# Degrees from a spare row of the adjacency products, single combines, gate sums on ScalarE, and a reordered front

## The diff under test

The front: TensorE's counting waits for two constants instead of all; the place fields of the edge records are written first for 48 columns, then come the ranks of the first units, then the other columns and the group table; the ranks' products wait for `last` alone; the taking of the group table moves behind the first two prepared attention tiles; the first product of `v` waits for it. Unused record slots are filled with -1024 instead of -1.

The adjacency: the one-hot rows 126 and 127 are filled with ones, so that row 127 of both matrices holds the sums over each source block; the number rows are made earlier, by VectorE.

The nodes: that row goes to memory and comes back as 100 rows, and two small products with a marker matrix give both degrees, in place of sums by VectorE and GpSimd. It is loaded ahead of x's own rows, of which two tiles come first. All tiles are combined singly instead of in pairs. The roots of the weighted degrees are taken first, and spread during the last gate turns. ScalarE sums each turned tile's columns while it moves it, and the gate's product has one column instead of 125 per tile. The expert's bias is loaded ahead of its matrix.

```diff
-            positions.count_groups(nc, dve, g)
-            positions.record_places(nc, dve, c)
-            positions.ranks(nc, dve, c, range(len(UNITS) - 1))
+            positions.record_places(nc, dve, c, slice(0, SECTION))
+            positions.ranks(nc, dve, c, range(FIRST_UNITS))
+            positions.record_places(nc, dve, c, slice(SECTION, EP))
+            positions.count_groups(nc, dve, g)
+            positions.ranks(nc, dve, c, range(FIRST_UNITS, len(UNITS) - 1))
...
     def count(self, pe, g):
-        pe.wait_ge(s["made"], MADE)
+        pe.wait_ge(s["made"], 2)
...
-        pe.wait_ge(s["past_made"], QUARTERS + 1)
+        pe.wait_ge(s["lasted"], 1)
...
-            positions.take_table(nc, dve, c, g)
             dve.wait_ge(s["weights"], 16 * 17)
...
             prepare(0, 0)
             prepare(1, 1)
+            positions.take_table(nc, dve, c, g)
+            v.tensor_tensor(b2, b2, beta[:], ALU.add).then_inc(s["tabled"], 1)
...
# adjacency
-            nc.gpsimd.tensor_copy(rows_h[:], g.iota[:, 0:P]).then_inc(numbered, 1)
-            nc.gpsimd.tensor_scalar(columns_h[:], g.iota[:], -float(CENTRE), None, ALU.add).then_inc(numbered, 1)
+            nc.gpsimd.memset(row[:, :, 0, :, MARKED:], 1.0).then_inc(numbered, 1)
...
-                v.tensor_tensor(rows[0], pairs(rows_h[:], P), field(j, 0, P), ALU.is_equal).then_inc(marked, 1)
+                v.tensor_tensor(rows[0][:, :, 0:MARKED // 2], pairs(g.rows_h[:, 0:MARKED], MARKED), field(j, 0, MARKED), ALU.is_equal).then_inc(marked, 1)
...
# nodes, sync
+            spare_row = arena[P - 1:P, 0:2 * T * DST].rearrange("p (x n) -> p x n", n=DST)[:, :, 0:NODES]
+            sp.dma_start(g.degree_rows.unsqueeze(0), spare_row).then_inc(s["rows_out"], 16)
+            sp.wait_ge(s["rows_out"], 16)
+            sp.dma_start(parts, g.degree_rows.rearrange("(m b) (t j) -> (b t) m j", m=2, j=NT)).then_inc(s["parts_in"], 16)
+            for name, tiles in (("own_first", slice(0, FIRST_T)), ("own_in", slice(FIRST_T, T))):
+                for cut in ROW_CUTS:
+                    sp.dma_start(g.x[cut, tiles], own[cut, tiles]).then_inc(s[name], 16)
...
# nodes, scalar
+                for k in range(KD):
+                    part = slice(k * NT, (k + 1) * NT)
+                    last = nc.scalar.activation(h[:, t, part], turn_bank(("gate", t))[:, part], ACT.Copy,
+                                                accum_out=column_sums[:, k, t:t + 1])
...
# nodes, vector
+            dve.wait_ge(s["degrees"], 1)
+            c.link(v.tensor_scalar(in_degree[r, :], banks[r, 3, T:2 * T], 1.0, None, ALU.max))
+            c.link(v.reciprocal(in_degree[r, :], in_degree[r, :]))
+            inverse_root()
+            dve.wait_ge(s["own_first"], 32)
...
-                combine_pair(t)
-            combine(T - 2)
-            combine(T - 1)
-            inverse_root()
+                combine(t)
...
+            dve.wait_ge(s["moved_out"], TURN["gate", T - 1] + 1)
+            v.reduce_sum(column_sum[:], column_sums[:], AX_X).then_inc(s["column_summed"], 1)
             dve.wait_ge(s["gate_done"], 1)
...
# nodes, tensor
+            def degrees():
+                pe.wait_ge(s["of_tile_made"], 1)
+                pe.wait_ge(s["parts_in"], 16)
+                for n in range(2):
+                    last = pe.matmul(banks[r, 3, n * T:(n + 1) * T], parts[:, n, :], of_tile, start=True, stop=True)
+                last.then_inc(s["degrees"], 1)
...
             for t in range(T - A_LAG, T):
+                if t == T - 1:
+                    spread_roots()
                 gate_turn(t)
-                gate(t - 1)
-            gate(T - 1)
+            pe.wait_ge(s["column_summed"], 1)
+            for k in range(KD):
+                last = pe.matmul(banks[0:EXPERTS_0, 7, 0:1], gate_t[:, k, :], column_sum[:, k:k + 1], start=(k == 0), stop=(k == KD - 1))
+            last.then_inc(s["gate_done"], 1)
```

More of the change, by code:

```diff
@@ L75 @@
 UNITS = [(0, 0, 1), (0, 1, BANKS)] + [(n, 0, min(BANKS, BLOCKS - n * BANKS)) for n in range(1, -(-BLOCKS // BANKS))]
+FIRST_UNITS = sum(n == 0 for n, _, _ in UNITS)
 MADE = 19
@@ L84 @@
 SLOT_TILES = (2 * NODES + EXPERTS * (P - 1)) // P
+NOWHERE = -1024.0
+MARKED = P - 2
 class Steps:
@@ L483, in bases @@
                         ALU.subtract).then_inc(s["base_made"], 1)
-        c.link(v.tensor_tensor(self.last, self.ps_first, self.groups, ALU.add))
+        v.tensor_tensor(self.last, self.ps_first, self.groups, ALU.add).then_inc(s["lasted"], 1)
+        dve.wait_ge(s["lasted"], 1)
     def count_groups(self, nc, dve, g):
@@ L784, in dots @@
                     c.settle()
+            c.step(v.tensor_copy(g.rows_h, g.iota[:, 0:P]))
+            c.step(v.tensor_scalar(g.columns_h, g.iota[:], -float(CENTRE), None, ALU.add))
             dve.wait_ge(s["q_ready"], T)
@@ L999, in project @@
                 for name, ps in (("q", ps_a), ("k", ps_b), ("v", ps_c)):
+                    if t == 0 and name == "v":
+                        pe.wait_ge(s["tabled"], 1)
                     pe.wait_ge(s[name + "_out"], t + 1)
@@ L1432, in nodes @@
         sums = m.sb("sums", [P, 2 * DST])
-        in_sum = sums[:].rearrange("p (m n) -> p m n", m=2)
+        parts = sums[0:T * T, 0:2 * NT].rearrange("p (m n) -> p m n", m=2)
+        of_tile = sums[0:T * T, 2 * NT:2 * NT + T]
         conv = sums[:, 0:T * GCN].rearrange("p (t n) -> p t n", t=T)
@@ L1556, in ec_normal, with gate_sums @@
                                      scale=n1.rstd(t)).then_inc(s["ec_normed"], 1)
+            def gate_sums(t):
+                act.wait_ge(s["turned_out"], TURN["gate", t] + 1)
+                for k in range(KD):
+                    part = slice(k * NT, (k + 1) * NT)
+                    last = nc.scalar.activation(h[:, t, part], turn_bank(("gate", t))[:, part], ACT.Copy,
+                                                accum_out=column_sums[:, k, t:t + 1])
+                last.then_inc(s["moved_out"], 1)
             for t in range(T):
@@ L1560, in _ @@
                 if t:
-                    evacuate(("gate", t - 1), h[:, t - 1, 0:KD * NT], turn_bank(("gate", t - 1))[:, 0:KD * NT])
-            evacuate(("gate", T - 1), h[:, T - 1, 0:KD * NT], turn_bank(("gate", T - 1))[:, 0:KD * NT])
+                    gate_sums(t - 1)
+            gate_sums(T - 1)
             act.wait_ge(s["shifted_ready"], 1)
@@ L1619, in _, with inverse_root @@
             c = Steps(dve, s["chain"])
[L1620 to L1630, removed]
+            v.reduce_sum(of_tile, g.ident[0:T * T, 0:T * T].rearrange("p (b t) -> p t b", t=T), AX_X).then_inc(s["of_tile_made"], 1)
+            def inverse_root():
+                c.link(v.tensor_scalar(degree[r, :], banks[r, 3, 0:T], 1.0, None, ALU.add))
+                c.link(v.tensor_scalar(positive[r, :], degree[r, :], 0.0, None, ALU.is_gt))
+                c.link(v.tensor_tensor(degree[r, :], degree[r, :], positive[r, :], ALU.mult))
+                c.link(v.tensor_tensor(degree[r, :], degree[r, :], positive[r, :], ALU.subtract))
+                c.link(v.tensor_scalar(degree[r, :], degree[r, :], 1.0, None, ALU.add))
+                inverse_square_root(v, c, guess[r, :], degree[r, :], half_i[r, :], root_y[r, :], root_off[r, :])
+                v.tensor_tensor(g.dinv[r, :], guess[r, :], positive[r, :], ALU.mult).then_inc(s["roots_ready"], 1)
+            dve.wait_ge(s["degrees"], 1)
[3 more added lines that the diff above has]
+            dve.wait_ge(s["own_first"], 32)
             def combine(t):
@@ L1669, in _ @@
-            for t in range(0, T - 2, 2):
-                if t == FIRST_T:
-                    degrees_in(1)
-                if t == HALF_T - 1:
-                    degrees_in(2)
-                combine_pair(t)
-            combine(T - 2)
-            combine(T - 1)
-            inverse_root()
-            dve.sem_inc(s["roots_ready"], 1)
-            dve.wait_ge(s["tail_in"], 16 * 5)
-            c.link(v.reciprocal(temperature[:], temperature[:]))
-            v.tensor_scalar(conv_spread, g.ones[:], b_conv[:, 0:1], None, ALU.mult).then_inc(s["spread_ready"], 1)
+            for t in range(T):
+                if t == FIRST_T:
+                    dve.wait_ge(s["own_in"], 32)
+                combine(t)
+                if t == FIRST_T:
+                    dve.wait_ge(s["tail_in"], 16 * 5)
+                    c.link(v.reciprocal(temperature[:], temperature[:]))
+                    v.tensor_scalar(conv_spread, g.ones[:], b_conv[:, 0:1], None, ALU.mult).then_inc(s["spread_ready"], 1)
@@ L1884, in turn_tile @@
                 last.then_inc(s["turned_out"], 1)
-            def degrees(n, bank, tiles, done, first=0):
-                for t in tiles:
-                    last = pe.matmul(banks[r, bank, first + t:first + t + 1], in_sum[r, n, t * NT:(t + 1) * NT], g.ones[r, 0:1],
-                                     start=True, stop=True)
-                last.then_inc(done, 1)
+            def degrees():
[4 more added lines that the diff above has]
```

(43 more changed lines are left out.)

85 lines of the change are left out of this document (20 added, 65 removed).

## The program it belongs to

```python
deg = maximum(segment_sum(ones, dst), 1.0)                 # edges into each node
xn = layernorm(x)
# layer 0: mean over incoming edges, then layernorm, then one expert out of 16 for all nodes
neigh_mean = segment_sum(xn[src], dst) / deg[:, None]
x = x + layernorm(xn @ W_self.T + neigh_mean @ W_neigh.T + bias) * gamma + beta + flow_attention(xn)
ec = layernorm(x)
scores = softmax(mean(ec, axis=nodes) @ Wg + bg); e = argmax(scores)
x = x + scores[e] * (ec @ We[e] + be[e])
# layer 1: graph convolution with edge weights and a loop on every node
deg_w = segment_sum(concat(edge_weight, ones(n)), dst_and_loops)
dinv = where(deg_w > 0, rsqrt(deg_w), 0)
norm = dinv[src] * w * dinv[dst]
agg = segment_sum((layernorm(x) @ W_conv)[src] * norm[:, None], dst) + b_conv
x = x + agg @ W_lin + b_lin + mix(layernorm(x))
x = x + mixture_of_8_experts(layernorm(x))
```

## The kernel as it stood

| what | us |
| --- | --- |
| median of three runs | 1744.83 |
| the profiled execution, its span | 1746.38, 1744.2 |
| TensorE (PE) busy | 1622.6 (93%) |
| VectorE, GpSimd, ScalarE busy | 795.2, 482.6, 348.6 |
| indirect DMAs of the sort (L414), 313 of them | 310.8 busy, 993 ns each |
| degree sums on TensorE (L1888), four groups | 0.49, 0.71, 1.15, 2.24 |
| gate products on TensorE (L1907), most tiles | 1.03 a tile |
| own rows: first of two loads issued, first use | 645.65, 660.95 |
| roots of the weighted degrees on VectorE (L1662 to L1667) | 757.27 to 760.71 |
| roots spread (L1950), first expert product (L1960) | 765.09, 767.88 |

### Profiler output for the unedited kernel

The page is one execution under the profiler, slowest core; times in us unless marked ns, Lnnn a source line. Parts: engine busy times, 40 slices in busy tenths (PEclk is TensorE's granted clock), DMA queues, the critical chain, the costliest instruction groups (busy, mean ns, idle before and its releaser), DMA issues. The chain is left out here.

```text
span 1744.2 us, 24816 instructions
## 1 busy us (share of the span) xinstructions
PE 1622.6 (93%) x7805; PEld 1017.8 (58%) x7806; DVE 795.2 (46%) x1876; ACT 348.6 (20%) x766; POOL 482.6 (28%) x456
## 2 busy tenths in 40 slices
PE   7379898999799999989999969999999999999998
PEld 3034334546477764454444567676777777676765
DVE  8954477456799988875674840000000000000002
ACT  0111111122232310121111522121212122121213
POOL 3777777777100027001110032000000000071005
PEclk9889998999899999989999979999999999999999
DMA  9000291010300011050002286282054102320004
GB/s 271 3 3 2 61 367 47 14 26 15 88 2 2 2 46 17 1 170 0 1 0 101 92 295 203 93 345 79 18 210 181 47 18 83 146 77 18 18 18 130
DMA packets 76146, 144.36 MB, mean 83 GB/s; under 512 B 21669, under 2 KB 23333, under 8 KB 71849
## 3 DMA queue, kind: packets, MB, share of 16 engines
q1 hardware_dynamic: 49415, 118.47, 19.6%
q0 software_dynamic: 18976, 11.11, 2.7%
q10 hardware_dynamic: 7682, 13.87, 2.4%
HBM read 107.63 MB, written 35.73 MB: 82 GB/s over the span
## 5 line engine op out<-in xcount | busy, mean ns | idle before, releaser
L2248 PEld LDWEIGHTS et_ps_h<-ex_turned,arena 128*128 128x128 f32 x3072 | 348.2, 193 | 15.4 <-issue 15.4
L2248 PE MATMUL et_ps_h<-ex_turned,arena 128*128 128x128 f32 x3072 | 348.5, 276 | 4.3 <-issue 4.3
L414 POOL DMA_INDIRECT sorted_edges<-fa_records,fa_edge_slot x313 | 310.8, 993 | 124.0 <-issue 100.5
L2258 PE MATMUL et_ps_y<-arena,et_hidden_t 128*128 x768 | 339.2, 595 | 0.0
L2163 DVE TENSOR_SCALAR ex_turned<-et_ps_t,ex_ln_g,ex_ln_b 128x128 f32<-128x128 f32 x96 | 32.8, 404 | 584.2 <-PE et_ps_t L2230 584.2
L2258 PEld LDWEIGHTS et_ps_y<-arena,et_hidden_t 128*128 128x128 f32 x768 | 142.8, 191 | 161.8 <-issue 161.8
L1265 PE MATMUL ad_ps<-ad_to,ad_row 128*128 128x320 bf16 x1056 | 193.8, 302 | 0.3 <-DVE ad_row L1225 0.3
L2134 POOL DMA_INDIRECT xn_rows<-slot_out,from_slots x10 | 12.1, 1214 | 479.4 <-issue 479.4
L2199 ACT ACTIVATE et_hidden_t<-et_ps_h,ex_b 128x128 f32<-128x128 f32 x384 | 109.5, 368 | 144.8 <-PE et_ps_h L2248 144.5
L1265 PEld LDWEIGHTS ad_ps<-ad_to,ad_row 128*128 128x128 bf16 x1056 | 104.1, 99 | 42.0 <-issue 0.7
L1261 PE MATMUL ad_ps<-ad_to,ad_row 128*128 128x320 bf16 x352 | 106.3, 302 | 11.8 <-SPq L1185 11.8
(11 more groups left out here) (444 smaller groups left out, 1881.5 us busy)
## 6 DMA issues: line engine op xcount, KB each, us to landing
arena<-L_ffn_W SPq DMA_DIRECT2D x16, 4096.0 KB, 19.0
slot_rows<-fa_zeros SPq DMA_DIRECT2D x1, 7424.0 KB, 28.0
slot_out<-fa_zeros SPq DMA_DIRECT2D x1, 7168.0 KB, 46.3
slot_out<-et_y ACTq DMA_DIRECT2D x24, 256.0 KB, 2.0
et_rows_in<-slot_rows ACTq DMA_DIRECT2D x24, 256.0 KB, 2.7
sorted_edges<-fa_records,fa_edge_slot POOLq DMA_INDIRECT x313
arena<-x SPq DMA_DIRECT2D x1, 2240.0 KB
neighbour<-fa_Wv SPq DMA_DIRECT2D x10, 224.0 KB
```

What stands on the lines that cost most here:

```text
L414: nc.gpsimd.indirect_dma_start(g.sorted_edges, bass.IndirectOffsetOnAxis(ap=self.edge_slot[0:rows, e:e + 1], axis=0), self.records[0:rows, ...
L2248: last = pe.matmul(ps_h[:, f % 2, i, :], x.weights[:, at:at + P], turned[:, k, :], start=(k == 0), stop=(k == KD - 1))
L2258: last = pe.matmul(ps_y[:], hidden_t[:, i, :], x.weights[:, bass.ds(buffer * (2 * HALF) + (HALF + i * D), D)], start=(i == 0), stop=(i == ...
```

## Expected

TensorE (93% busy) was taken to bound the kernel, so gains come only where it idles or loses work. Front 4.3 us plus nodes stage 6 us gave 10.3 us less, 1734.5 us; range 1727 to 1742.

## Timing with the edit

New time over old: 0.9955, so close to no change.

The changed kernel takes 1736.93 us (median of 7 runs, 1733.57 to 1739.99) where the kernel before, timed beside it, takes 1744.83 (7 runs, 1742.35 to 1747.94). The ratio is 0.9955, with a 95% interval of 0.9943 to 0.9967: 7.9 us less. The profiled execution of the changed kernel took 1739.99 us, the slowest of the seven, with a span of 1738.2.

The account below looks back on a forecast made before the run.

Parts of the forecast that it names:

- The front: Start of the adjacency stage: an earlier first scatter moves the whole back-to-back train; 4 us, 4.3 with the iota copies.
- the nodes stage: From the end of adjacency to the first expert product: work leaves TensorE and VectorE then sets the end; 6 us.
- The index rows: Front, before the adjacency products: the iota copies (number rows) were taken to be worth 0.3 us.
- VectorE's ten tiles: Nodes stage: singly combined tiles of 9.23 us run from 659 to 752, last normalisation before at 757.39: 5 us.
- column sums on ScalarE: Nodes stage: they cost about what the removed gate products did.
- The early roots: Before the first expert product: roots taken early free another 1 to 2 us, part of which load or clock may take.
- The clock: Before the first expert product: a lower clock after the idling may take back part of the early roots' 1 to 2 us.
- The way to slower: Nodes stage: two degree loads in series take 15 us, VectorE ends 6.5 us later, about 1747 us; chance of slower 0.04.

## Looking back

### Why the prediction was right, and where it was off

The change made the kernel 7.9 us faster (1744.83 to 1736.93 us; ratio 0.9955, 0.9943 to 0.9967); 10.3 us were predicted, 4.3 from the front and 6 from the nodes stage. Faster was right. The front brought what was said or a little more, the nodes stage about half, so the sum came as near as it did partly by the one making up for the other.

**The front: right.** The prediction said that the 313 scatters run back to back, so that a first scatter 4 us earlier moves the whole train and the start of the adjacency products. The first scatter did come at 28.66 us instead of 32.38. This is the main cause of the measured gain: with the front alone put back to its old order the kernel took 1738.27 us, some 5 us more than the changed kernel beside it (1733.42), a ratio of 0.9985 instead of 0.9953. And with the scatters held until 35.12 it took 1739.75, by its ratio 6 to 7 us more: what the train loses at its start is lost at the end.

The times show this; single traces don't. In the profiled execution the last scatter came 1.14 us later than before, and the adjacency 0.34 later. With the old front the adjacency began at 447.77 in its one trace, with the new one at 449.44, 446.80 and 448.80; with the scatters held it began 3.2 us later than the mean of those three, half of the delay. The reason for the first trace is that VectorE's sums and products of two SBUF tiles hold a scatter that starts under them (1.49 us instead of 0.97; under an instruction with one operand in PSUM 0.97). Over the whole train the scatters took 12.2 us above 0.97 us each in that trace and 7.2 before: these 5.0 us match what was lost, the 3.72 us of the earlier start and the 1.14 of the later end. In the trace with the old front it was 6.5. While the attention tiles are prepared, the new front's train loses 3.7 to 4.1 us in three of six traces and 1.0 to 2.2 in the others. With one operand of each in PSUM the loss there was 1.2 to 1.7 us in four traces, and the adjacency began some 2 us earlier on the mean; no gain in time could be measured from that alone (1733.90 against 1733.42 us). That the executions differ by where the scatters and the VectorE instructions happen to meet is an inference.

**The index rows: right, and small.** The adjacency's first product came 5.53 us behind the last scatter, 6.33 before: 0.8 us where 0.3 were said.

**VectorE's ten tiles: right.** TensorE's last node product was said to end near 738 instead of 747, after which VectorE sets the end; it ended at 734.9. The degrees were said to come by 655, the roots to end at 659 and the last normalisation to start at 752 instead of 757.39. The degree products came at 654.38, the first tile began at 658.97, the tiles followed each other after 9.23 us, and the last normalisation started at 751.77: 5.6 us earlier, from a first node product at the same time (645.72 and 645.69). That column sums on ScalarE cost about what the removed gate products did was right too: from the last normalisation to the step that takes the gate's result it was 3.8 us, and 3.9 before.

**The early roots: the step that failed.** "Early roots free another 1 to 2 us before the first expert product", of which the prediction allowed the load or the clock to take back a part, was wrong in sign. Before, the expert's matrix was asked for at 763.93, and the spreading of the roots stood in the wait for it:

```profile
763.93 1.96 SPq L1506 DMA_DIRECT2D arena<-L_ffn_We  x4
765.09 2.96 PE L1950 MATMUL no_banks<-ident,dinv 125*128 125x125 f32 x20
767.88 7.03 PE L1960 MATMUL no_banks<-arena 128*125 128x512 f32 x16
```

More than half of the spreading was so paid for by the load. Not all: in a version with nothing in the way, and the matrix asked for first, it was used 2.66 us after its issue, and here 3.95, so that early spreading could have freed an estimated 1.3 us. Now the matrix is asked for at 758.79, with the bias issued ahead of it, and is used 4.43 us later, after TensorE has waited 3.68 us with nothing to do. The roots themselves, 3.6 us on VectorE, moved to the head of the ten tiles, where most of it counts. With roots and spreading put back late the kernel took 1728.36 us, a ratio of 0.9926 instead of 0.9953, and the first expert product came 114.8 us after the first node product instead of 117.5. So of the 5.6 us only 4.7 reached the first expert product (117.5 us instead of 122.2).

**The clock: named, and it took its part.** The prediction said that a lower clock after the idling may take some back. With the degree sums and gate products gone, TensorE was busy 3.01 us of the ten from 735 to 745, at a granted clock of 0.68, where before it was busy throughout at 1.00; from 755 to 765 it had 0.50, the lower of its two levels (1.2 of 2.4 GHz). The first two expert tiles took 10.19 us instead of 7.03, and the first projection came only 3.1 us earlier. Products that nothing reads, put into TensorE's gaps, brought the clock from 0.68 back to 1.00 there and those two tiles to 7.13 us. The Trainium skill (TensorE: Matmul & The Clock Gate, Part 1) says that the throttled clock is the default, and activity releases it; the 0.68 and 1.00 agree. Up to the first projection the stage kept 3.1 us in this pair of traces (2.8 to 4.9 over two traces of the kernel before and three of the changed one), with the index rows 3.9, where the times say 1.0 to 4.2 for everything but the front. Some 5 and some 3 us make the 7.9.

**The way to slower** was that the two degree loads in series take as long as the own rows did, 15 us. They took no more than 8.7 (645.68 to 654.38, when TensorE was done with the first product), and no product waited for them.

**What stays open.** Which executions get the stretched train; where in a typical execution the front's 5 us lie, since no trace shows them whole; why combining in pairs, which shortens the stage by 3.8 us in the trace, leaves the time where it was (1732.55 us, 0.9955); and whether a higher clock in the gaps, with the first projection 1.2 to 2.7 us sooner behind the first expert product, brings anything: the time stayed there too (1734.87 us, 0.9964, 0.9950 to 0.9977).

### What to carry to other kernels

Before work is moved ahead of a load, look whether it fills the wait for that load: there it is free as far as the wait reaches, and at the head of the chain that sets the end it isn't. Where a long train of back-to-back issues sets a start, its first issue is worth as much as its pace, and whatever holds its issues up belongs into the sum. Judge a change of a few us by times and by a version with one part put back, not by the difference of two spans: here one of the spans was 3.8 us longer in a stage that nobody had touched.

### What the runs showed of the hardware

- A scatter of 128 records by indirect DMA costs GpSimd 0.97 us and 0.30 us of issue, 1.27 us apart; under a VectorE instruction with two SBUF tiles (0.69 us) it took up to 1.5 us, the longer the more of that was left, and under one with an operand in PSUM 0.97.
- A row on one partition goes to memory and comes back as 100 rows in at most 8.7 us from the first issue to the first use, which stood behind another product; the second transfer was issued 5.5 us after the first (645.68, 651.21).
- The expert's matrix was used 2.66 us after its issue where it went first (one trace), 4.43 us after where the bias, repeated on all partitions, went 0.6 us ahead of it (4.0 to 4.9 in nine traces).
- Twenty products that spread the roots took 2.40 us where TensorE had been kept at work, 3.31 us at a granted clock of 0.70 (752 to 756, late roots), and 4.47 us at 0.51 (744 to 749, the changed kernel).
